# Index bounds of the indirect DMAs in a two-layer graph kernel: none on the gathers, held in registers for the scatters

## What was changed

The gathers are issued without a bound. The three bounds are loaded once into registers of GpSimd, and two of them are used by the scatters (the sums and the merges) and by the sorting pass. `N - 1` is loaded too, and no instruction uses it. The tables, the indices and the order of the DMAs stay as they are.

```diff
+        bounds = {}
...
                         target, bass.IndirectOffsetOnAxis(ap=pos[:, h, j:j + 1], axis=0), load4[:, h, j, :],
-                        None, bounds_check=P * T - 1, oob_is_err=False).then_inc(ph.sent[h], 16)
+                        None, bounds_check=bounds[P * T - 1], oob_is_err=False).then_inc(ph.sent[h], 16)
...
                             got[:, h, g, j, 0:c], None, tab,
-                            bass.IndirectOffsetOnAxis(ap=st_gat[:, h, g, j:j + 1], axis=0),
-                            bounds_check=N - 1, oob_is_err=False).then_inc(ph.gat[h], 16)
+                            bass.IndirectOffsetOnAxis(ap=st_gat[:, h, g, j:j + 1], axis=0)).then_inc(ph.gat[h], 16)
...
                         ph.table, bass.IndirectOffsetOnAxis(ap=st_sca[:, h, j:j + 1], axis=0), run[:, h, j, :],
-                        None, bounds_check=TR - 1, oob_is_err=False).then_inc(ph.sent[h], 16)
+                        None, bounds_check=bounds[TR - 1], oob_is_err=False).then_inc(ph.sent[h], 16)
...
                     ph.table, bass.IndirectOffsetOnAxis(ap=es.widx[:, b:b + 1], axis=0), merged[:, b, :],
-                    None, bounds_check=TR - 1, oob_is_err=False).then_inc(ph.stored, 16)
+                    None, bounds_check=bounds[TR - 1], oob_is_err=False).then_inc(ph.stored, 16)
...
+            bounds.update({n: pool.snap(pool.to_reg(n)) for n in (N - 1, TR - 1, P * T - 1)})
             if_unsorted(pool, resort_pool)
             edge_pool(pool, e0)
```

More of the change, by code:

```diff
@@ L1293, in batch @@
                         by_low, bass.IndirectOffsetOnAxis(ap=pos[:, 0, j:j + 1], axis=0), load4[:, 0, j, :],
-                        None, bounds_check=P * T - 1, oob_is_err=False).then_inc(sort_sent, 16)
+                        None, bounds_check=bounds[P * T - 1], oob_is_err=False).then_inc(sort_sent, 16)
             batch(0, True)
```

## The program it belongs to

```python
h = x @ W_enc.T + b_enc
for l in range(2):
    m = relu(concat([h[src], h[dst]]) @ Wm1[l].T + bm1[l]) @ Wm2[l].T + bm2[l]
    agg = segment_sum(m, dst, num_segments=50000)
    h = layer_norm(h + concat([h, agg]) @ Wu[l].T + bu[l]) * gamma[l] + beta[l]
x = layer_norm(x + h @ W_out.T + b_out)
for hop in range(2):                        # rows summed by src, gathered by dst
    agg, deg = x @ W[hop], ones
    for _ in range(hop + 1):
        agg = segment_sum(w[:, None] * agg[dst], src)
        deg = segment_sum(w[:, None] * deg[dst], src)
    outs.append(adaptive_enc(where(deg > 0, agg / deg, 0) + b[hop]))
out = layer_norm(x + concat(outs))
```

## The kernel as it stood

| | |
|---|---|
| time, median of 3 runs | 4112.76 us (4112.74 to 4114.36) |
| span of the profiled execution (its page and its trace) | 4112.5 us |
| GpSimd busy | 2782.8 us, 68% |
| TensorE, VectorE, ScalarE busy | 2043.4, 1888.6, 1251.8 us |
| chain that ended last | POOL 35%, PE 27%, issue 19%, DVE 11%, DMA 3% |
| gathers of e0: first and last start | 31.2 to 797.6 us |
| gathers of e1 | 1181.2 to 1929.0 us |
| gathers of e2 | 2492.3 to 2974.1 us |
| gathers of e3 | 3013.5 to 3495.7 us |
| bytes moved | 482.73 MB, mean 117 GB/s |

### One profiled run, no edit

The page is one execution under the profiler, slowest core; times in us unless marked ns, Lnnn a source line. Parts: engine busy times, 40 slices in busy tenths (PEclk is TensorE's granted clock), DMA queues, the critical chain, the costliest instruction groups (busy, mean ns, idle before and its releaser), DMA issues.

```text
span 4112.5 us, 57279 instructions
## 1 busy us (share of the span) xinstructions
PE 2043.4 (50%) x12361; PEld 1700.4 (41%) x12363; DVE 1888.6 (46%) x8740; ACT 1251.8 (30%) x2912; POOL 2782.8 (68%) x2779
## 2 busy tenths in 40 slices
PE   3444444479954454445899991000000000498995
PEld 3333333368843333333688881000000000487885
DVE  3433333355534333333588883111111111499999
ACT  0000010158840010101577771111111111355554
POOL 4777777767637777777676005777767777677776
PEclk8565655689976555555899995555555555656555
DMA  7433333157731111111566662111111111455564
GB/s 281 151 137 124 138 137 108 42 183 245 246 118 41 46 45 45 45 46 42 169 210 211 207 194 61 45 46 45 45 43 45 45 46 45 143 185 184 184 184 138
DMA packets 288452, 482.73 MB, mean 117 GB/s; under 512 B 65296, under 2 KB 119640, under 8 KB 288392
## 3 DMA queue, kind: packets, MB, share of 16 engines
q1 hardware_dynamic: 212712, 364.18, 26.8%
q0 software_dynamic: 75680, 117.90, 10.7%
HBM read 286.54 MB, written 208.65 MB: 120 GB/s over the span
## 4 chain that ended last, share of the span: by engine, by line
POOL 35%; PE 27%; issue 19%; DVE 11%; DMA 3%; SPq 2%; POOLq 1%; ACT 1%; DVEq 0%; ACTq 0%
POOL got L499 20%; POOL hop L508 9%; PE ps L838 6%; POOL msg_sum L508 5%; PE ps L871 4%; PE ps L873 4%; PE ps L552 3%; PE ps L902 3%; DVE res L1055 2%; DVE stats L986 2%; PE ps L876 2%; PE ps L543 1%; DVE junk L348 1%; DVE yy L1095 1%; PE ps L375 1%
## 5 line engine op out<-in xcount | busy, mean ns | idle before, releaser
L499 POOL DMA_INDIRECT got<-n_table,st_gat x392 | 393.8, 1005 | 182.3 <-issue 118.3
L576 PE MATMUL ps<-part,src_eq 128*128 128x129 f32 x16 | 4.2, 442 | 1025.2 <-DMA part<-hop 1025.2
L499 POOL DMA_INDIRECT got<-in_x_dram,st_gat x392 | 398.7, 1017 | 154.6 <-issue 117.0
L508 POOL DMA_INDIRECT msg_sum<-run,st_sca x392 | 386.8, 987 | 147.1 <-issue 118.6
L508 POOL DMA_INDIRECT hop<-run,st_sca x392 | 383.6, 978 | 119.5 <-issue 118.9
L543 PE MATMUL ps<-ident,got 128*128 128x128 f32 x784 | 178.4, 418 | 567.3 <-DMA got<-in_x_dram,st_gat 285.2
L919 ACT ACTIVATE aT<-ps 128x512 f32<-128x512 f32 x588 | 329.4, 594 | 332.3 <-PE ps L838 324.6
L576 PEld LDWEIGHTS ps<-part,src_eq 128*128 128x128 f32 x16 | 3.6, 329 | 1025.6 <-DMA part<-hop 1025.6
L348 DVE CUSTOM_DVE_ANT_0 junk<-ps,hot 128x256 f32<-128x256 f32 x392 | 166.4, 424 | 549.6 <-PE ps L372 549.6
L499 POOL DMA_INDIRECT got<-x_table,st_gat x196 | 198.8, 1014 | 296.7 <-SPq L1370 237.3
L543 PEld LDWEIGHTS ps<-ident,got 128*128 128x128 f32 x784 | 157.1, 223 | 577.6 <-issue 306.4
(11 more groups left out here) (225 smaller groups left out, 5611.2 us busy)
## 6 DMA issues: line engine op xcount, KB each, us to landing
hop<-zeros SPq DMA_DIRECT2D x66, 774.0 KB, 5.2
rin<-msg_sum SPq DMA_DIRECT2D x196, 258.0 KB
xin<-in_x_dram SPq DMA_DIRECT2D x196, 256.0 KB
msg_sum<-zeros SPq DMA_DIRECT2D x33, 774.0 KB, 23.4
hin<-hop SPq DMA_DIRECT2D x98, 258.0 KB
rin<-hop SPq DMA_DIRECT2D x98, 258.0 KB
n_table<-res SPq DMA_DIRECT2D x98, 256.0 KB
hin<-n_table SPq DMA_DIRECT2D x98, 256.0 KB
```

What stands on the lines that cost most here:

```text
L499: pool.indirect_dma_start(got[:, h, g, j, 0:c], None, tab, bass.IndirectOffsetOnAxis(ap=st_gat[:, h, g, j:j + 1], axis=0), bounds_check=N ...
L508: pool.indirect_dma_start(ph.table, bass.IndirectOffsetOnAxis(ap=st_sca[:, h, j:j + 1], axis=0), run[:, h, j, :], None, bounds_check=TR - ...
```

## Expected

GpSimd's indirect DMAs were taken to bound the edge phases; 1134 gathers x 15 ns = 17 us for the check, MOVEs zero, so 4112.8 - 17 = 4096 us, between 4035 and 4116 us.

## Measured

Change in run time: -1.5%.

The changed kernel takes 4054.33 us (median of 4 runs, 4050.2 to 4057.95) against 4113.56 us for the kernel before (median of 4, 4112.74 to 4115.85; one run more than in the table above): a ratio of 0.9854, 95% interval 0.9841 to 0.9866, or 59 us less.

The account below looks back on a forecast made before the run.

Parts of the forecast that it names:

- GpSimd sets the pace of the four edge phases: In all four edge phases GpSimd is the pacemaker; of 1176 gathers only the first 42 are off the path.
- The 29 ns MOVE: Load of the bound ahead of each indirect DMA; counted as zero because the sequencer runs 15.8 us ahead at the gathers.
- serial MOVEs: Rival: the MOVEs of some 1960 edge-phase indirect DMAs are serial, another 57 us, time near 4040 us; one chance in eight.
- The gap of 0.30 us: Idle time between two indirect DMAs on GpSimd; claimed to belong to the indirect DMA, not the MOVE, and to stay.
- one comparison for 128 indices: The check inside a gather's 997 ns on GpSimd; guessed at 15 ns, for 1134 gathers 17 us less.
- The sorting passes count for nothing: Sorting passes run beside the node stages, so they were claimed to add nothing to the kernel's time.
- The way to slower: GpSimd builds an unbounded gather's descriptors by a longer path: 20 ns more for 1134 gathers, 23 us, 4136 us; slower by over 0.2%: 0.09.

Follow-up runs that it names:

- e1: Not a run but the second edge phase of the kernel, with 392 gathers; it took 792.4 us in the kernel before and 772.0 us in the changed kernel.

## Review

### Why the direction and the mechanism were right and the size was not

The main cause, outright: GpSimd's own work for one gather goes from 997 to 944 ns when it has no bound, and some 1134 of the 1176 gathers lie on the path, GpSimd's indirect DMAs following one another. 1134 x 53 ns = 60 us; measured were 59 us (4113.56 to 4054.33).

- **GpSimd sets the pace of the four edge phases, and all but the first 42 gathers are on the path.** Right. The four phases lost 18.5, 20.4, 9.6 and 12.1 us, where 53 ns for each gather would make 18.6, 20.8, 10.4 and 10.4; the two node stages between them changed by 0.2 us or less, and the last grew by 2.4. With the bound off in the first two phases only, 37 us went (4114.57 to 4077.36), and from the first gather of the third phase to the end the kernel kept its 1620 us. A small misreading changed nothing: the row gives 987 ns as the mean of a scatter, not 0.98 us.
- **The 29 ns MOVE, the register load ahead of every indirect DMA, is worth nothing.** Right to about 0.1%. The reason given was that the sequencer runs 15.8 us, some 12 DMAs, ahead of the engine. With all checks kept and all bounds in registers, so that no MOVE was left, the kernel took 4115.65 us against 4120.27, ratio 0.9988 (0.9978 to 0.9998), where serial MOVEs would have given 57 us. With the bound off the gathers alone and the scatters' MOVEs kept, the ratio was 0.9860 against 0.9854 for the whole change. The Trainium skill ("TensorE: Matmul & The Clock Gate", section "Architectural detail: the array is 16× 32×32, not 1× 128×128") puts the depth of GpSimd's queue at 8. The trace of before shows 12 DMAs between the last MOVE of a gather and that gather; for how far the sequencer is ahead the trace decides.
- **The gap of 0.30 us belongs to the indirect DMA and stays.** Right: it is 0.30 us in the kernel after too, with no MOVE left, and issue ahead of the 392 gathers of the second edge phase (e1) sums to 118.2 us where it was 118.3.
- **"It is one comparison for 128 indices, so I guess 15 ns, half of a MOVE's length": here the prediction failed.** The term measured 53 ns, 3.5 times the guess, and so 17 us became 59 and 4096 us became 4054. The yardstick was wrong in kind: a MOVE is the sequencer's work, and its 29 ns say nothing of what a check adds to GpSimd's own work for a gather. No row of the kernel before isolated that, since gathers and scatters both carried a check. That the check is what costs was shown by keeping it and leaving out every MOVE: the gathers took 1000 ns and the kernel 4115.65 us. What GpSimd does in these 53 ns, and whether they grow with the number of indices, stays open. That the time lay inside the range of 4035 to 4116 us was luck: the range reached so low only to allow for serial MOVEs, which fell.
- **The sorting passes count for nothing.** Right: with the bound off their scatters alone these fell from 972 to 962 ns, and the kernel got no faster (ratio 1.0015, 1.0005 to 1.0025).
- **The way to slower, 20 ns more for an unbounded gather,** fell: it takes 944 ns, 53 less. What was longer than before was a bounded gather in the error mode, 1010 ns, and that kernel took 1.0039 times the time of before (1.0025 to 1.0053).

The Trainium skill ("DMA: Bandwidth & Descriptors", section "SWDGE vs HWDGE vs iDMA") says that GpSimd's DMAs are software: "a Q7 core runs C++ to compute the descriptor bytes". The traces fit this: each indirect DMA keeps GpSimd busy for 0.94 to 1.01 us (medians), and an option of the instruction changes that length while the bytes moved stay at 482.7 MB.

### What to carry to other kernels

Where GpSimd is the pacemaker by its indirect DMAs (here 1.3 us for each, one behind the other), count those on the path and look at the options of each instruction: a bound on a gather whose indices are all in range cost 53 ns of 1300, or 4%. Hoisting the register loads ahead of such instructions brought 0.1% here (ratio 0.9988), where the sequencer is seen to be ahead of the engine. And when two parts of a change would by chance give the same sum (53 ns x 1134 and 29 ns x 1960), no total can tell them apart; leave out one part.

### What the runs showed of the hardware that was not expected

- The price of a check was 53 ns on a gather of 512 to 516 byte rows, and a scatter of 16 byte rows lost only 10 ns with it (972 to 962), in a kernel whose other scatters grew by 8 to 12 ns at the same time. Whether the direction or the row makes the difference wasn't tried.
- A bound in error mode costs 66 ns over none (1010 against 944 ns), in skip mode 56 ns on the same chip (1000 against 944). The 10 ns between the modes are no more than the 12 ns by which untouched instructions changed (next point), so they are less sure than the 53.
- Instructions that were not touched changed length: the edge scatters took 984 ns, not 972, in the kernel whose sorting scatters had no bound, and their minimum went from 966 to 971 ns in the kernels whose gathers all had none. In e1 of the kernel before and of the changed one, the first indirect DMA after a change between gathers and scatters is 40 to 50 ns longer than the third, and the second 10 to 30 ns. So the length of one is not quite independent of what else the program sends to GpSimd; the cause stays open.
- The same kernel took 4113.56, 4120.27 and 4114.57 us as medians in three sets of runs, a spread of 7 us and so more than the 5 us between some variants. Times are therefore compared within one set.
